# Routed expert tiles of 128 slots instead of 256, with down weights read in place

**Profiler page.** How to read it: one execution, slowest core, us unless ns; L and a number is a source line. 1 busy time by engine, 2 the same in 40 slices (tenths; PEclk the granted TensorE clock), 3 DMA queues, 4 the chain that set the end, 5 groups by cost and what they waited for, 6 DMA issues and landing times.

```text
span 949.8 us, 17790 instructions
## 1 busy us (share of the span) xinstructions
PE 812.3 (86%) x5518; PEld 458.1 (48%) x5518; DVE 559.6 (59%) x1212; ACT 510.4 (54%) x1010; POOL 374.5 (39%) x500
## 2 busy tenths in 40 slices
PE   4649999999999997999999999877998199999900
PEld 4423344344344443444444443234776199999900
DVE  3269777677777785777787877039302034444356
ACT  0200667676676664777666677754442055556512
POOL 2200243222243334343336252220577545555555
PEclk9955799999899998899999999997996599999965
DMA  5161322431010311010311000042111212222172
GB/s 102 51 168 52 99 69 86 145 108 52 1 36 19 119 52 53 2 35 19 119 51 52 3 1 1 2 149 52 37 54 52 73 44 71 69 71 63 48 186 79
DMA packets 59888, 60.41 MB, mean 64 GB/s; under 512 B 9440, under 2 KB 53995, under 8 KB 57378
## 3 DMA queue, kind: packets, MB, share of 16 engines
q1 hardware_dynamic: 52866, 49.84, 18.3%
q0 software_dynamic: 4544, 8.47, 2.8%
q10 hardware_dynamic: 2400, 1.11, 0.6%
HBM read 36.87 MB, written 22.95 MB: 63 GB/s over the span
## 4 chain that ended last, share of the span: by engine, by line
PE 78%; issue 5%; DMA 5%; DVE 4%; ACT 4%; SPq 2%; POOL 1%; ACTq 0%; POOLq 0%; DVEq 0%
PE bank L1190 15%; PE bank L1123 14%; PE bank L1174 14%; PE bank L1323 7%; PE bank L1340 7%; PE bank L1126 3%; PE bank L1260 3%; PE bank L1268 3%; ACT probs L956 3%; DMA QK<-qk_parts 3%; PE bank L1098 2%; PE bank L1200 1%; PE bank L1305 1%; PE bank L1315 1%; DMA probs<-in_kb 1%
## 5 line engine op out<-in xcount | busy, mean ns | idle before, releaser
L1446 DVE TENSOR_REDUCE rowmax<-bank 128x1 f32<-128x512 f32 (+3 forms) x608 | 366.2, 657 | 122.3 <-PE bank L1126 85.9
L956 ACT ACTIVATE probs<-bank 128x512 f32<-128x512 f32 (+1 forms) x608 | 330.4, 576 | 160.3 <-PE bank L1174 153.5
L1123 PE MATMUL bank<-QK 72*128 72x512 bf16 (+3 forms) x768 | 229.9, 351 | 19.6 <-DMA QK<-qk_parts 19.6
L1174 PE MATMUL bank<-QK 75*128 75x512 bf16 (+3 forms) x768 | 225.4, 341 | 14.1 <-ACT probs L956 6.5
L1190 PE MATMUL bank<-probs,vg 128*32 128x512 f32 (+3 forms) x1536 | 168.5, 511 | 2.6 <-POOL probs L830 2.4
L1174 PEld LDWEIGHTS bank<-QK 75*128 75x128 bf16 x768 | 68.1, 99 | 176.5 <-ACT probs L956 138.7
L830 POOL TENSOR_SCALAR_AFFINE_SELECT probs<-probs 128x512 f32<-128x512 f32 x128 | 81.2, 635 | 172.5 <-ACT probs L956 159.6
L1123 PEld LDWEIGHTS bank<-QK 72*128 72x128 bf16 x768 | 76.1, 102 | 94.2 <-DVE rowmax L1446 50.1
L882 POOL DMA_INDIRECT routed_results<-QK x78 | 76.7, 983 | 79.9 <-DVE QK L1663 66.7
L1126 PE MATMUL bank<-maskb,identb 128*128 128x128 bf16 x512 | 104.8, 232 | 0.0
L874 POOL DMA_INDIRECT routed_rows<-QK,row_at x64 | 61.7, 964 | 46.1 <-DVE QK L1519 26.9
(11 more groups left out here) (187 smaller groups left out, 779.0 us busy)
## 6 DMA issues: line engine op xcount, KB each, us to landing
QK<-qk_parts SPq DMA_DIRECT2D x96, 192.0 KB
qk_parts<-parts SPq DMA_DIRECT2D x16, 384.0 KB, 2.6
routed_rows<-empty_row SPq DMA_DIRECT2D x13, 390.0 KB, 4.3
QK<-routed_rows SPq DMA_DIRECT2D x39, 130.0 KB, 2.2
QK<-routed_results SPq DMA_DIRECT2D x16, 256.0 KB, 5.3
QK<-in_up_w SPq DMA_DIRECT2D x1, 2048.0 KB, 9.4
v_all<-in_down_w SPq DMA_DIRECT2D x8, 256.0 KB, 6.1
out<-QK SPq DMA_DIRECT2D x8, 256.0 KB, 2.3
```

Source lines behind the costliest of these rows:

```text
L956: act.activation(pr4[:, u % PR, h:h + pack(w), 0:w], exp_bank[XBANK[nx][0]][:, 0:w * pack(w)].rearrange("p (h t) -> p h t", h=pack(w)), AC ...
L1123: m = mm(bank[:, w * n:w * n + w], QS4[0:KA, q % NG, h0 + n, P * i:P * i + P], KS4[0:KA, q % NG, h0 + n, c0:c0 + w], start=True, stop=not ...
L1174: m = mm(exp_bank[bank][:, w * n:w * n + w], KS4[0:KB, q, h + n, P * j:P * j + P], QS4[0:KB, q, h + n, t0:t0 + w], start=True, stop=True)
L1446: dve.tensor_reduce(rowmax[:, q % 2, h0:h0 + nh, i, c0 // CH], row_bank[RBANK[NR * (q % NG) + f][0]][:, 0:w * nh].rearrange("p (h s) -> p ...
```

**Timings so far.**

| | us |
|---|---|
| median of 3 runs | 950.49 (946.69 to 951.3) |
| profiled execution | 951.56 |
| its span | 949.8 |
| TensorE busy in the span | 812.3 (86%) |
| VectorE busy | 559.6 (59%) |
| ScalarE busy | 510.4 (54%) |
| GpSimd busy | 374.5 (39%) |
| stretch 755.7 to 902.3 (the expert tiles), 146.60 long: TensorE busy | 146.56 |
| the same stretch: VectorE, ScalarE, GpSimd busy | 59.59, 83.34, 72.56 |

**Task.**

```python
top_scores, top_idx = jax.lax.top_k(jax.nn.sigmoid(xf @ gate_w + bias), 2)     # weights w [T, 8]
up = jnp.einsum('th,ehi->tei', xf, up_w) + up_b                                # 128 -> 512
hact = jax.nn.gelu(up, approximate=False)
eo = jnp.einsum('tei,eih->teh', hact, down_w) + down_b                         # 512 -> 128
combined = jnp.einsum('teh,te->th', eo * 0.1, w)
out = (shared + combined).reshape(b, s, h)
out = out / (jnp.max(jnp.abs(out), axis=-1, keepdims=True) + 1e-06)
```

**Change tried.** The tile has 128 slots, so there are 71 tiles. The down weights are not copied: TensorE reads the expert's number into a register and addresses them where they lie. The copy of the turned rows out of PSUM moves from ScalarE to VectorE. VectorE reads the expert number once a tile instead of twice. Two small tables of the routing lie elsewhere, since they are longer, and the writes that clear the slot table are cut anew.

```diff
-SLOTS = 256
+SLOTS = 128
 ST = SLOTS // P
 MOST = B * T // SLOTS
 NS = 2 * MOST + E - 1
...
-        filled = wq[:, 0:E * MOST].rearrange("p (e k) -> p e k", e=E)
-        past = ones16[0:1, 0:2 * NS * E].bitcast(F32).rearrange("p (k e) -> p k e", k=NS)
+        filled = rest[:, :, :].rearrange("p a t -> p (a t)")[:, 0:E * MOST].rearrange("p (e k) -> p e k", e=E)
+        past = o_sb[0:1, :, :].rearrange("p a t -> p (a t)")[:, 0:NS * E].rearrange("p (k e) -> p k e", k=NS)
...
# ScalarE
-            def take(j, k):
-                act.wait_ge(slotT_filled, SCHUNK * j + k + 1)
-                act.activation(slotT[:, k % 2, :], ps[6 + k % 2][:, 0:SLOTS], ACT.Copy).then_inc(slotT_copied, 1)
...
             def step(j, k, peeled):
-                if not peeled or k + 2 < NS % SCHUNK:
-                    take(j, k + 2)
                 if not peeled or k + 1 < NS % SCHUNK:
                     gelus(j, k + 1)
...
# TensorE
             def step(j, k, peeled):
                 if not peeled or k + 2 < NS % SCHUNK:
                     turn_rows(j, k + 2)
+                e = pe.value_load(expert_of[0:1, bass.ds(SCHUNK * j + k, 1)], min_val=0, max_val=E - 1)
                 if not peeled or k + 1 < NS % SCHUNK:
                     up(j, k + 1)
                 pe.wait_ge(slot_gelu, IT * (SCHUNK * j + k + 2))
-                pe.wait_ge(down_copied, SCHUNK * j + k + 1)
                 pe.wait_ge(slot_weighted, SCHUNK * j + k + 1)
                 for t in range(ST):
                     for m in range(IT):
                         last = mm(ps[4 + k % 2][:, P * t:P * t + P], hact[:, k % 2, m, P * t:P * t + P],
-                                  dr[:, k % 2, m, :], start=(m == 0), stop=(m == IT - 1))
+                                  dw[:, bass.ds(e, 1), m, :].rearrange("p n h -> p (n h)"), start=(m == 0), stop=(m == IT - 1))
                 last.then_inc(slot_down, 1)
...
# VectorE
-            def copy_down(j, k):
-                e = dve.value_load(expert_of[0:1, bass.ds(SCHUNK * j + k, 1)], min_val=0, max_val=E - 1)
-                dve.tensor_copy(dr[:, k % 2, :, :].rearrange("p c h -> p (c h)"),
-                                dw[:, bass.ds(e, 1), :, :].rearrange("p n c h -> p (n c h)")).then_inc(down_copied, 1)
+            def take(j, k):
+                dve.wait_ge(slotT_filled, SCHUNK * j + k + 1)
+                dve.tensor_copy(slotT[:, k % 2, :], ps[6 + k % 2][:, 0:SLOTS]).then_inc(slotT_copied, 1)
...
             def step(j, k, peeled):
+                more = not peeled or k + 3 < NS % SCHUNK
+                if more:
+                    e = dve.value_load(expert_of[0:1, bass.ds(SCHUNK * j + k + 3, 1)], min_val=0, max_val=E - 1)
                 dve.wait_ge(slot_down, SCHUNK * j + k + 1 + 2)
                 if not isinstance(j, int) or j > 0:
                     dve.wait_ge(results_sent[k], 16 * ST * j)
-                for t in range(ST):
-                    last = dve.tensor_scalar(slot_out[:, k, t, :], ps[4 + k % 2][:, P * t:P * t + P],
-                                             slot_rows[:, k, t, W_COL:W_COL + 1], None, ALU.mult)
-                last.then_inc(slot_weighted, 1)
-                if not peeled or k + 2 < NS % SCHUNK:
-                    copy_down(j, k + 2)
-                if not peeled or k + 3 < NS % SCHUNK:
-                    copy_up(j, k + 3)
+                dve.tensor_scalar(slot_out[:, k, 0, :], ps[4 + k % 2][:, 0:P],
+                                  slot_rows[:, k, 0, W_COL:W_COL + 1], None, ALU.mult).then_inc(slot_weighted, 1)
+                if more:
+                    copy_up(j, k + 3, e)
+                    take(j, k + 3)
```

More of the change, by code:

```diff
@@ L92 @@
 PREFILL_ROWS = 6
-PREFILL_AT = [(q, u, 0) for q in range(NG) for u in (2, 5, 8, 10)][:NS * ST // PREFILL_ROWS]
+PREFILLS = -(-NS * ST // PREFILL_ROWS)
+PREFILL_AT = [(q, u, 0) for q in range(NG) for u in (2, 5, 8, 10)][:PREFILLS]
 CHORE_UNITS = (0, 1, 4, 5, 6, 7, 8)
@@ L423, in adaln_block @@
         ur = vg_flat[:, 0:2 * I].rearrange("p (s i) -> p s i", s=2)
-        dr = vg_flat[:, 2 * I:4 * I].rearrange("p (s c h) -> p s c h", s=2, c=IT)
         ring = SCHUNK * ST * F32_ROW
@@ L525, in adaln_block @@
         up_copied = sem("up_copied")
-        down_copied = sem("down_copied")
         slot_gelu = sem("slot_gelu")
@@ L626, in prefill @@
             def prefill(n):
-                rows = P * PREFILL_ROWS
-                sp.dma_start(routed_dram[rows * n:rows * (n + 1), :].rearrange("(n p) d -> p n d", p=P),
-                             empty_row[:, :].unsqueeze(1).broadcast_to([P, PREFILL_ROWS, F32_ROW]))\
+                first, end = PREFILL_ROWS * n, min(PREFILL_ROWS * (n + 1), NS * ST)
+                sp.dma_start(routed_dram[P * first:P * end, :].rearrange("(n p) d -> p n d", p=P),
+                             empty_row[:, :].unsqueeze(1).broadcast_to([P, end - first, F32_ROW]))\
                   .then_inc(prefilled, 16)
@@ L1045, in gelus @@
                                    bias=ubr[:, k % SCHUNK, m:m + 1]).then_inc(slot_gelu, 1)
-            take(0, 0)
-            take(0, 1)
             gelus(0, 0)
             def step(j, k, peeled):
-                if not peeled or k + 2 < NS % SCHUNK:
-                    take(j, k + 2)
                 if not peeled or k + 1 < NS % SCHUNK:
@@ L1629, in _, with copy_up @@
             dve.tensor_scalar(expert_of[:, :], expert_f[:, :], float(E - 1), None, ALU.min).then_inc(table_done, 1)
-            def copy_up(j, k):
-                e = dve.value_load(expert_of[0:1, bass.ds(SCHUNK * j + k, 1)], min_val=0, max_val=E - 1)
+            def copy_up(j, k, e=None):
+                if e is None:
+                    e = dve.value_load(expert_of[0:1, bass.ds(SCHUNK * j + k, 1)], min_val=0, max_val=E - 1)
                 dve.tensor_copy(ubr[:, k % SCHUNK, :], ub[:, bass.ds(e, 1), :].rearrange("p n d -> p (n d)"))
@@ L1646, in _ @@
             copy_up(0, 0)
-            copy_down(0, 0)
             copy_up(0, 1)
-            copy_down(0, 1)
             for c in range(NC):
@@ L1654, in _ @@
                 dve.tensor_tensor(a, ps[2 + c % 2][:, :], a, ALU.add).then_inc(acc_started, 1)
+            take(0, 0)
+            take(0, 1)
             dve.wait_ge(slot_up, IT)
             copy_up(0, 2)
+            take(0, 2)
             def step(j, k, peeled):
+                more = not peeled or k + 3 < NS % SCHUNK
+                if more:
+                    e = dve.value_load(expert_of[0:1, bass.ds(SCHUNK * j + k + 3, 1)], min_val=0, max_val=E - 1)
                 dve.wait_ge(slot_down, SCHUNK * j + k + 1 + 2)
```

**After the run.** Slower: a run takes 1.6% more time than it did.

The kernel became slower: 966.57 us median of 6 runs (960.09 to 968.58) against 950.62 (946.69 to 955.56), a ratio of 1.0158 with a 95% interval of 1.0123 to 1.0193, or about 15 us. The profiled execution was the shortest of the six, and its expert tiles start 5.1 us earlier than in the profile of before; over all the profiles here they start anywhere from 748.7 to 755.7 us. So stages are compared by their length, not by where they end.

The account below looks back on a forecast made before the run. The prediction took the ring of six row buffers, not TensorE, to bound the changed expert stage: 71 tiles at 1.95 us, 138.5 us, 7 us less, plus about 1.5 us at the end, gave 942 us, range 931 to 960.

Parts of the forecast that it names:

- the forecast's main sum: Routed expert stage: ring pitch of 1.95 us times 71 tiles, 138.5 us, 7 us less, plus about 1.5 us at the end.
- A tile of half the size costs TensorE half, and 71 tiles cost 132 us.: TensorE in the expert stage: about 1.87 us a tile, 132.4 us for 71, 13 us less through fewer padding slots.
- The ring of six buffers, not TensorE, sets the pitch, at 1.95 us.: Row buffers: one is free after 5.86 us, wanted three tiles later, after 5.6; pitch 1.95 us, stage 138.5 us.
- TensorE's read is exposed when the ring holds the turn back, and 71 tiles at 2.2 us make 960 us.: TensorE's queue, strongest way to slower: expert-number read no longer hidden; 71 tiles 156 us, kernel 960; chance of slower 0.22.
- VectorE and ScalarE do not bind after the change.: Expert stage: each loses a copy, neither bound before, and with about 1.3 us of work a tile neither should after.
- The end gives back 1.5 us.: End of the expert stage: one send a tile in place of two, and shorter last products, save about 1.5 us.

**Why the prediction was wrong.**

The main cause of the slower kernel is TensorE's instruction queue, to which the forecast's main sum gave no time at all. Per tile it now reads an expert number (0.6 us) and sends the down products with register addresses (0.6 us in place of 0.1); with the loop's arithmetic that makes 2.16 us in the loop, while the array's work is 1.89. With the read and the register addresses left out, at the same amount of work, the kernel took 947.2 us in place of 966.6, and the stage 147.3 us in place of 164.2. The forecast was 942 us, with a stage of 138.5.

- *A tile of half the size costs TensorE half, and 71 tiles cost 132 us.* Right for the array: 1.89 us a tile, with a stage of 137.8 us, its slow first tiles included, in the run without read and register addresses and with twelve row buffers, against 148.3 before. The 13 us forecast as less work were 10.5. The queue's part did not halve: waits, read and four address steps come once a tile at either size, and there are 71 tiles now and not 39.
- *The ring of six buffers, not TensorE, sets the pitch, at 1.95 us.* This is the step that failed. In the loop of the changed kernel the turn of rows waited for reloaded rows once, 0.8 us, between 765 and 895, and the weight loads of the up products waited 20.4 us with nothing but the queue ahead of them. The loop's pitch was 2.16 us, 2.27 with the ends of its turns. The ring is a real limit but the second one: without the read and the register addresses, the stage came to 2.07 us a tile with six buffers, with waits for rows, and to 1.94 with twelve, with next to none.
- *On the other side: TensorE's read is exposed when the ring holds the turn back, and 71 tiles at 2.2 us make 960 us.* The place was right and the size near (the stage came to 2.31 us a tile, and the kernel to 966.6); the condition was wrong. The ring need not hold anything back: with twelve buffers and no waits for rows the loop still went at 2.16 us. And the read is only part of it; with the read kept and the register addresses left out, twelve buffers gave 1.90 us a tile and 935.8 us. The rows of before showed a queue that keeps ahead at 3.73 us a tile; they did not show whether it could at half of that.
- *VectorE and ScalarE do not bind after the change.* Right: 67.6 and 81.8 us busy in 164.2, and with the queue's part and the ring lifted neither held TensorE up. Yet with the tile size alone changed, and the copies left where they were, TensorE waited for VectorE's copy of the up weights in every second tile: 2.40 us a tile, and a kernel of 968.4 us. So leaving the down weights' copy alone would not have made the half tile faster.
- *The end gives back 1.5 us.* Near: the last send starts 1.5 us after the last product, where it started 3.6 after it before, so 2.0 us.

The page "Advanced Engine Details and Errata" of the Trainium skill, in its section on the sequencer loop, says that a sequencer pushes an engine's instructions into a queue and carries out control instructions itself. On these two points the trace agrees: TensorE's read (302 ns), its 151 ns of register work and the address steps stand one after the other in the queue's own rows, and the array is idle behind them when it has caught up.

**What to carry to other kernels.**

Before a tile is halved, write down what each engine's queue does once per tile whatever its size (waits on values of a counter, reads into registers, register addresses, the end of the loop), and compare that sum with the new, halved time of the work, not with the old. A queue's step costs more than its recorded time: here 32 to 46 ns on record meant 0.11 to 0.12 us, so count the spacing of the steps and not their length. An engine that was busy for all of its stage, as TensorE was before, told nothing of how full its queue was; the rows of its queue in the view by line do, and so does "issue" ahead of an engine that should never wait. A cost moved from an engine with spare time to the one that bounds the stage can be free at one tile size (949.8 us with tiles of 256) and show at half of it. And two limits can lie close together: with the queue relieved or the ring doubled the kernel took 947.2 and 949.9 us, and only with both done 937.4 and 935.8.

**What the runs showed of the hardware.**

- Products with a register address were no slower in the array (0.89 us for a tile's down products, fixed or not), but slow to issue: 0.6 us for a tile's down products and their weight loads, against 0.1 us with fixed addresses. The four recorded address steps are 46 ns each, but 0.12 us apart, which makes up the difference.
- In TensorE's queue of the changed kernel most steps began 54 to 81 ns after the one before had ended, whatever they did.
- The same tile went at 1.90 us written out and at 2.16 us in the loop, with the same read and addresses. From the read's last step to the wait ahead of the down products the queue took 0.2 us written out, where the waits' values are constants, and 0.7 us in the loop, where they are worked out.
- The end of a turn of the loop cost the array 0.55 to 0.58 us when its queue had no lead. With fixed down addresses and twelve buffers, where the queue had a lead, turns lay 1.89 or 1.90 us apart across it. Part of the cost is the branch:

```profile
L556 DVEq COMPARE_BRANCH  x3: 56/56/56, 837.1 to 864.3; - x3
...
L556 PEldq COMPARE_BRANCH  x2: 207/207/207, 849.4 to 863.0; - x2
```

The view is by line, of the kernel after: 207 ns in TensorE's queue, 56 in VectorE's. The Trainium skill's page "Advanced Engine Details and Errata", section on control flow timing, states about 108 ns for a compare-and-branch; neither engine agrees, and the measurement decides.
